# First layer of a convolutional block: 192 channels split 128 + 64 instead of 96 + 96, bias on VectorE, three ring-weight buffers instead of two

### Which function is being tuned?

```python
B, C, H, W = (2, 192, 128, 128)
HID = 4 * C; TDF = 16; HIDT = HID + TDF; KS = 5
...
xn2 = _ln(xs, g2, b2)
h1 = _gelu(xn2 @ fc1_w + fc1_b)
hcat = jnp.concatenate([h1, x_td], axis=-1)
img = hcat.transpose(0, 2, 1).reshape(b, HIDT, h, w)
conv = jax.lax.conv_general_dilated(img, dw_w, window_strides=(1, 1), padding=((KS // 2, KS // 2),) * 2,
                                    dimension_numbers=('NCHW', 'OIHW', 'NCHW'), feature_group_count=HIDT)
conv = _gelu(conv + dw_b[None, :, None, None])
x_ffn = (hcat + conv.reshape(b, HIDT, n).transpose(0, 2, 1)) @ fc2_w + fc2_b
```

### Which lines change?

The scaled weights of the linear layer are stored as 192 plain rows, the bias apart from them. A tile's 192 channels are contracted in one matmul of 128 rows and one of 64; the 64-row parts of two tiles, four tiles apart, lie in rows 0 to 63 and 64 to 127 of the array and write two PSUM banks. A band is loaded by three transfers instead of one. VectorE adds the bias in PSUM before the GELU, in an operation of its own for each band. The rows of ones, and the memsets that write them, are gone. `TB` has three buffers: three groups are loaded at a chunk's start, and each later one three groups ahead instead of two.

```diff
-    d.w1 = t("fc1_scaled", (KC + 1, 2, HID))
+    d.w1 = t("fc1_scaled", (C, HID))
+    d.b1 = t("fc1_bias", (1, HID))
...
-                    nc.vector.tensor_scalar(w1[0:KC, k, :], raw[:, k, :], g2[:, k:k + 1], None, ALU.mult)
-                nc.vector.memset(w1[KC:KC + 1, 0, :], 0.0)
+                    nc.vector.tensor_scalar(w1[:, k, :], raw[:, k, :], g2[:, k:k + 1], None, ALU.mult)
                 ve.wait_ge(s_bias, 1)
                 for o, src in enumerate((pS[0:1, 0:3, :].rearrange("p t m -> p (t m)"), pP[0:1, 0:HID // 2])):
                     half = slice(o * (HID // 2), (o + 1) * (HID // 2))
-                    ins = nc.vector.tensor_tensor(w1[KC:KC + 1, 1, half], src, brow[:, half], ALU.add)
+                    ins = nc.vector.tensor_tensor(w1b[:, half], src, brow[:, half], ALU.add)
...
-        w1c = sb("w1c", [KC + 1, 2, P])
-        xn = sb("xn", [KC + 1, 2, 2, TY * W])
+        HALF = TY * W // 2
+        FEW = C - P
+        w1c = sb("w1c", [P, 2, P])
+        bias = sb("bias", [P, P])
+        xn = sb("xn", [P, 2, 3 * HALF])
         TA = sb("TA", [P, 2, CG, P])
-        TB = sb("TB", [P, 2, CG, P])
+        TB = sb("TB", [P, 3, CG, P])
...
-        b_in = [sem(f"b_in{k}") for k in range(2)]
-        s_ones = sem("s_ones")
+        b_in = [sem(f"b_in{k}") for k in range(3)]
+        b_uses = [len(range(k, GROUPS, 3)) for k in range(3)]
+        s_bias = sem("s_bias")
...
-        xt_v = d.xt.rearrange("b (k p) y t n -> b y p k (t n)", k=2)
+        xt_v = d.xt.rearrange("b c y t n -> b y c (t n)")
 
         def band(slot):
-            if slot < 2:
-                return xn[:, slot, :, :]
-            return g[0:KC + 1, slot - 2, :].rearrange("p (k n) -> p k n", k=2)
+            return xn[:, slot, :] if slot < 2 else g[:, slot - 2, 0:3 * HALF]
...
                 def load_band(j):
-                    sp.dma_start(band(j % 4)[0:KC], xt_v[j // NY, j % NY]).then_inc(xn_in[j % 4], 16)
+                    here, src = band(j % 4), xt_v[j // NY, j % NY]
+                    sp.dma_start(here[:, 0:2 * HALF], src[0:P]).then_inc(xn_in[j % 4], 16)
+                    for u in range(2):
+                        sp.dma_start(here[u * FEW:(u + 1) * FEW, 2 * HALF:3 * HALF],
+                                     src[P:C, u * HALF:(u + 1) * HALF]).then_inc(xn_in[j % 4], 16)
...
                 def load_w1(i):
-                    sp.dma_start(w1c[0:KC, :, :], d.w1[0:KC, :, bass.ds(i * P, P)]).then_inc(w1_in, 16)
-                    sp.dma_start(w1c[KC:KC + 1, :, :], d.w1[KC:KC + 1, :, bass.ds(i * P, P)]).then_inc(w1_in, 16)
+                    some = bass.ds(i * P, P)
+                    sp.dma_start(w1c[:, 0, :], d.w1[0:P, some]).then_inc(w1_in, 16)
+                    for u in range(2):
+                        sp.dma_start(w1c[u * FEW:(u + 1) * FEW, 1, :], d.w1[P:C, some]).then_inc(w1_in, 16)
+                    sp.dma_start(bias[:, :], d.b1[:, some].broadcast_to([P, P])).then_inc(w1_in, 16)
...
+                    for n in range(3):
                         load_weights(TB, d.TB, i * P + n * CG, n, b_in)
...
-                            load_weights(TB, d.TB, i * P + (n + 2) * CG, n % 2, b_in)
+                        if n + 3 < GROUPS:
+                            load_weights(TB, d.TB, i * P + (n + 3) * CG, n % 3, b_in)
...
-                    for slot in range(2):
-                        if i:
-                            gp.wait_ge(g_out[slot], i * (16 * GROUPS // 2) + 16)
-                            nc.gpsimd.memset(band(2 + slot)[KC:KC + 1], 1.0).then_inc(s_ones, 1)
...
                 def hidden(i, j):
                     slot = j % 4
-                    te.wait_ge(xn_in[slot], i * (16 * BANDS // 4) + 16 * (j // 4 + 1))
-                    if j in (2, 3):
-                        te.wait_ge(s_ones, i * 2 + (j - 1))
+                    te.wait_ge(xn_in[slot], i * (48 * BANDS // 4) + 48 * (j // 4 + 1))
                     if j >= 4:
                         te.wait_ge(s_h, i * BANDS + (j - 3))
                     elif j % 2 == 0:
                         te.wait_ge(s_g, i * GROUPS + (j // 2 + 1))
+                    here, bank = band(slot), 2 * (j % 4)
                     for t in range(NX):
-                        for k in range(2):
-                            mm = nc.tensor.matmul(pB[:, 2 * (j % 4) + t // 4, (t % 4) * P:(t % 4 + 1) * P],
-                                                  band(slot)[0:KC + k, k, t * P:(t + 1) * P], w1c[0:KC + k, k, :],
-                                                  start=(k == 0), stop=(k == 1))
+                        nc.tensor.matmul(pB[:, bank + t // 4, (t % 4) * P:(t % 4 + 1) * P], here[:, t * P:(t + 1) * P],
+                                         w1c[:, 0, :], start=(t % 4 == 0), stop=False)
+                    for t in range(NX // 2):
+                        for u in range(2):
+                            few = slice(u * FEW, (u + 1) * FEW)
+                            mm = nc.tensor.matmul(pB[:, bank + u, t * P:(t + 1) * P],
+                                                  here[few, 2 * HALF + t * P:2 * HALF + (t + 1) * P], w1c[few, 1, :],
+                                                  start=False, stop=(t == NX // 2 - 1))
                     mm.then_inc(s_fc1, 1)
...
-                    te.wait_ge(b_in[slot], i * (16 * GROUPS // 2) + 16 * (n // 2 + 1))
+                    te.wait_ge(b_in[n % 3], i * (16 * b_uses[n % 3]) + 16 * (n // 3 + 1))
...
-                            nc.tensor.matmul(cells(out(0), 0, P, NY)[:, :, 0:NY - 1], TB[0:32, slot, chan(0), :],
+                            nc.tensor.matmul(cells(out(0), 0, P, NY)[:, :, 0:NY - 1], TB[0:32, n % 3, chan(0), :],
...
-                    act.wait_ge(s_fc1, i * BANDS + (j + 2))
+                    act.wait_ge(s_bias, i * BANDS + (j + 1))
...
+                def biased(i, j):
+                    ve.wait_ge(s_fc1, i * BANDS + (j + 2))
+                    two = pB[:, 2 * (j % 4):2 * (j % 4) + 2, :].rearrange("p a (t c) -> p (a t) c", c=P)
+                    nc.vector.tensor_tensor(two, two, bias[:, :].unsqueeze(1).to_broadcast([P, NX, P]), ALU.add)\
+                        .then_inc(s_bias, 1)
+
                 with ve.Fori(0, CH) as i:
+                    ve.wait_ge(w1_in, i * 64 + 64)
+                    for j in range(BANDS):
+                        biased(i, j)
                     for n in range(GROUPS):
                         summed(i, n)
...
```

More of the change, by code:

```diff
@@ L142, in phase_tokens @@
         raw = sb("raw", [KC, 2, HID])
-        w1 = sb("w1", [KC + 1, 2, HID])
+        w1 = sb("w1", [KC, 2, HID])
+        w1b = sb("w1b", [1, HID])
         g2 = sb("g2", [KC, 2])
@@ L285, in _ @@
                 sp.wait_ge(s_w1, 1)
-                sp.dma_start(d.w1[0:KC], w1[0:KC, :, :]).then_inc(o_cat, 16)
-                sp.dma_start(d.w1[KC:KC + 1], w1[KC:KC + 1, :, :]).then_inc(o_cat, 16)
+                sp.dma_start(d.w1.rearrange("(k p) n -> p k n", k=2), w1[:, :, :]).then_inc(o_cat, 16)
+                sp.dma_start(d.b1, w1b[:, :]).then_inc(o_cat, 16)
                 sp.wait_ge(s_off, 2)
@@ L1492, in _ @@
                     store(CH, n, n)
-                sp.wait_ge(w1_in, 32 * CH + 32)
+                sp.wait_ge(w1_in, 64 * CH + 64)
                 for k in range(2):
-                    sp.wait_ge(xn_in[k], 16 * (CH * BANDS // 4 + 1))
+                    sp.wait_ge(xn_in[k], 48 * (CH * BANDS // 4 + 1))
                     sp.wait_ge(g_out[k], 16 * (CH * GROUPS // 2 + 2))
@@ L1506, in _ @@
                 nc.gpsimd.memset(h[:, :, NY:SLOTS:PAD], 0.0).then_inc(pads, 1)
-                gp.wait_ge(pads, 1)
-                nc.gpsimd.memset(g[KC:KC + 1, :, :], 1.0).then_inc(s_ones, 2)
                 gp.wait_ge(s_cat, 2)
@@ L1540, in _ @@
                                             ident[:, :]).then_inc(pre_pe, 1)
-                te.wait_ge(cleared, 3)
+                te.wait_ge(cleared, 2)
                 te.wait_ge(s_cat, 2)
@@ L1586, in convolved @@
                             last = r == 3 and u == 1
-                            nc.tensor.matmul(cells(out(0), 0, P, NY)[:, :, 0:NY - 1], TB[0:32, slot, chan(0), :],
+                            nc.tensor.matmul(cells(out(0), 0, P, NY)[:, :, 0:NY - 1], TB[0:32, n % 3, chan(0), :],
                                              cells(h[:, n * CG + chan(0), :], 0, 32)[:, :, 1:NY], start=False, stop=last)
-                            nc.tensor.matmul(out(1), TB[32:56, slot, chan(1), :],
+                            nc.tensor.matmul(out(1), TB[32:56, n % 3, chan(1), :],
                                              cells(side[:, slot, chan(1), :], 32, 56)[:, :, 0:NY], start=False, stop=last)
-                            nc.tensor.matmul(out(2), TB[64:89, slot, chan(2), :],
+                            nc.tensor.matmul(out(2), TB[64:89, n % 3, chan(2), :],
                                              cells(side[:, slot, chan(2), :], 64, 89)[:, :, 0:NY], start=False, stop=last)
```

(5 more changed lines are left out.)

### What does the profiler show before the change?

One profiled execution on the slowest core, in us unless ns is written; L12 is line 12 of the kernel. 1 busy time (PEld: TensorE's weight loads), 2 busy tenths in 40 slices (PEclk: granted clock), 3 DMA queues, 4 the chain that ended last, 5 costly groups with the idle time before them and its releaser, 6 DMA issues. The chain is left out here.

```text
span 7467.8 us, 106440 instructions
## 1 busy us (share of the span) xinstructions
PE 6011.7 (81%) x35950; PEld 4460.6 (60%) x36012; DVE 3464.0 (46%) x8338; ACT 2547.5 (34%) x5429; POOL 1352.5 (18%) x1867
## 2 busy tenths in 40 slices
PE   6775676899999999888899889888889709999029
PEld 4443444677777777768678677677778504566003
DVE  5677776655555555310110101114444327988342
ACT  3443443455555555423233133200000044444103
POOL 0006634750000000110110201103222101111001
PEclk8776667999999999999899899968999859999569
DMA  3332551464344310477877778737887663444779
GB/s 90 93 93 77 155 154 42 132 182 126 111 117 114 111 48 28 129 213 196 241 211 215 219 209 231 217 106 211 217 220 213 167 247 100 112 110 104 240 210 310
DMA packets 994328, 1180.71 MB, mean 158 GB/s; under 512 B 239247, under 2 KB 837604, under 8 KB 970758
## 3 DMA queue, kind: packets, MB, share of 16 engines
q1 hardware_dynamic: 705180, 879.82, 41.0%
q0 software_dynamic: 82016, 214.01, 10.1%
q10 hardware_dynamic: 206858, 83.18, 5.0%
HBM read 732.48 MB, written 504.50 MB: 166 GB/s over the span
## 5 line engine op out<-in xcount | busy, mean ns | idle before, releaser
L1696 DVE TENSOR_TENSOR f_g<-f_g,f_h 128x2048 f32<-128x2048 f32 x98 | 224.7, 2292 | 1630.6 <-ACT f_g L1638 1630.6
L1886 PE MATMUL j_p<-j_w,j_s 128*128 128x192 f32 x3072 | 566.5, 336 | 97.3 <-DMA j_std<-summed_pixels 97.1
L1886 PEld LDWEIGHTS j_p<-j_w,j_s 128*128 128x128 f32 x3072 | 523.6, 196 | 122.9 <-DMA j_std<-summed_pixels 99.9
L1587 PE MATMUL f_pB<-f_h,f_TB 32*128 32x240 f32 x1568 | 477.3, 428 | 136.3 <-DMA f_TB<-ring_weights 79.6
L2333 DVE SCALAR_TENSOR_TENSOR m_pC<-m_u,m_wp,m_pC 128x289 f32<-128x289 f32 (+5 forms) x1120 | 532.1, 553 | 102.0 <-PE m_pC L2249 99.7
L2249 PE MATMUL m_pC<-m_u,m_diag 128*128 128x306 f32 (+4 forms) x1664 | 558.0, 478 | 0.9 <-DVE m_acc L2340 0.9
L1259 DVE TENSOR_REDUCE a_mxs<-a_pS 128x4 f32<-128x1024 f32 x256 | 313.5, 1225 | 522.4 <-PE a_pS L1098 522.4
L1193 ACT ACTIVATE a_eT<-a_pT 128x512 f32<-128x512 f32 x512 | 305.5, 597 | 687.4 <-PE a_pT L1107 687.4
L1414 POOL DMA_DIRECT2D f_side<-f_h x392 | 230.4, 595 | 1530.1 <-ACT f_h L1630 704.5
L1591 PE MATMUL f_pB<-f_side,f_TB 25*128 25x256 f32 x1568 | 502.0, 444 | 0.0
L1589 PE MATMUL f_pB<-f_side,f_TB 24*128 24x256 f32 x1568 | 502.0, 444 | 0.0
(11 more groups left out here) (288 smaller groups left out, 12073.1 us busy)
## 6 DMA issues: line engine op xcount, KB each, us to landing
summed_pixels<-f_g SPq DMA_DIRECT2D x98, 1024.0 KB, 12.1
j_s<-summed_pixels SPq DMA_DIRECT2D x128, 768.0 KB
f_xn<-xhat_tiles SPq DMA_DIRECT2D x98, 768.0 KB, 5.6
f_g<-xhat_tiles SPq DMA_DIRECT2D x96, 768.0 KB, 5.3
tile_weights<-taps_flat SPq DMA_DIRECT2D x128, 392.0 KB, 4.9
f_TA<-tile_weights SPq DMA_DIRECT2D x98, 512.0 KB, 9.8
f_TB<-ring_weights SPq DMA_DIRECT2D x98, 512.0 KB, 11.2
ring_weights<-taps_flat SPq DMA_DIRECT2D x112, 392.0 KB, 4.7
```

What stands on the lines that cost most here:

```text
L1587: nc.tensor.matmul(cells(out(0), 0, P, NY)[:, :, 0:NY - 1], TB[0:32, slot, chan(0), :], cells(h[:, n * CG + chan(0), :], 0, 32)[:, :, 1:NY ...
L1886: nc.tensor.matmul(dst, s[:, n % 2, px, c, b * P:(b + 1) * P], w2[:, c, :], start=(c == 0), stop=False)
```

### How long did it take before?

| | before |
|---|---|
| median of 3 runs | 7457.06 us |
| profiled execution, its own time | 7469.48 us |
| its span | 7467.8 us |
| TensorE (PE) busy | 6011.7 us, 81% |
| VectorE (DVE) busy | 3464.0 us, 46% |
| ScalarE (ACT) busy | 2547.5 us, 34% |
| granted TensorE clock, mean | 0.873 |
| DMA, mean over the span | 158 GB/s |
| the linear layer's matmul instructions, first to last start | 3092.8 to 4708.4 us |
| ScalarE GELU of a band, 128x1024 | 192 of 1926 ns |
| VectorE sum of a group, 128x2048 | 98 of 2292 ns |

### Did it help?

The kernel now needs 1.6% less time.

The changed kernel takes 7337.28 us (median of 4 runs, 7326.79 to 7362.96) against 7459.49 us before (4 runs). The ratio is 0.9841, 95% interval 0.9824 to 0.9857, so about 122 us less. Two kernels of the experiments had one execution each at a granted clock of 0.71 (8379.97 and 8276.73 us); these two are left out of the times given for them.

The account below looks back on a forecast made before the run. The prediction took TensorE to bound the linear layer before and transfers to hold its bands and limit the convolution's gain after. Gains of 80 and 35 us against 19 us of costs gave 96 us less, 7361 us, between 7280 and 7430.

Parts of the forecast that it names:

- the linear layer was TensorE's before: Linear layer: TensorE sets the pace, 3.58 us a band, busy all 40 us; ScalarE needs 1.93 us a band.
- a band would need 12 matmul times, 2.7 us: Linear layer: eight full matmuls plus four side-by-side pairs cut a band from 16 to 12 matmul times, 2.7 us.
- the transfers would hold it at 3.1 us: Linear layer: transfers, busy 0.87 at 219 GB/s, keep a 786 KB band from coming in under about 3.1 us.
- The linear layer's gain, 80 us: Linear layer: 0.45 us less a band for some 180 bands, 80 us.
- The third buffer, 35 us: Convolution: a third buffer removes TensorE's 79.6 us wait for ring matrices; about half comes back as gain, 35 us.
- the transfers limit the convolution: Convolution: transfers are 0.87 busy and ScalarE waits 162.7 us for stores, so only half the removed wait is gained.
- The costs, 19 us: Each chunk: fifth matrix load before band 4, about 2 us, and bias step in the tail, about 1.2 us, six times each.
- The way to a slower kernel: Linear layer: transfer stalls halve the clock for a third of bands, 64 lose 1.8 us each; about 7570 us, slower 0.08.
- The sum: Whole kernel: linear layer's 80 us and buffer's 35 us, against 19 us of costs, make 96 us less, 7361 us.

### Why the time fell, and why the prediction held in size but not in every step

**The main cause is that the small parts of two tiles run side by side in the array.** With the linear layer's part of the change alone (two ring-matrix buffers as before) the kernel took 7360.98 us against 7457.64 us, some 97 of the 122 us; a band of 1,024 pixels fell from 3.57 to 3.07 us. When both 64-row parts lay in the same rows, so that nothing could pair, a band took 3.96 us and the kernel 7530.59 us (1 run), slower than before. The split by itself costs; the pairing pays.

**That the linear layer was TensorE's before: right.** TensorE was busy in all of a 40 us stretch in the middle of the layer, before and after the change.

**That a band would need 12 matmul times, 2.7 us, and that the transfers would hold it at 3.1 us: the number was near by luck, the mechanism wrong.** This is the step that failed. 219 GB/s at a busy share of 0.87 had been read as a limit near 252 GB/s, but the transfers brought 257 GB/s at a share of 0.83, and 276 GB/s at 0.92 in a variant of the full change in which every second band did its 64-row matmuls first. What holds the band at 3.07 us is TensorE itself: 12 matmul times of 0.2233 us (3.573 / 16) make 2.68 us, and the other 0.39 us are two passages a band between matmuls of 128 rows (full height) and of 64 rows (half height), about 0.2 us each. The prediction had no term for them. Three kernels agree on it: 3.96 - 3.57 = 0.39 us for two passages without pairing, 3.07 - 2.68 = 0.39 us with it, and 2.875 - 2.68 = 0.19 us in that variant, which has one passage a band. The Trainium skill says of such a change, in "TensorEngine Tiling (Array Packing)", Tiling Modes: "Changing tiling mode (not just tile) drains the TensorE"; the trace agrees in that each passage costs time, 0.2 us.

**The linear layer's gain, 80 us: measured 90 us.** The prediction took 0.45 us off 180 bands (its own 3.58 and 3.1 us make 0.48). Measured were 0.50 us on the 31 spacings of each of six chunks, 93 us by that count and 90.5 us as the sum of the six stretches of GELUs, from the first start to the last end (712.4 to 621.8 us).

**The third buffer, 35 us: about 10 us alone, about 24 us beside the new linear layer.** With three ring-matrix buffers and nothing else changed the kernel took 7449.92 us against 7457.64 us (ratio 0.9987, 0.9977 to 0.9996). Between the linear layer's part alone and the full change lie 24 us. The two parts alone add up to a ratio of 0.9869 where the full change has 0.9841, a difference within the intervals, so that an interplay is not shown. It was right that TensorE's 79.6 us of waiting for ring matrices would go and that other waits would take its place. It was wrong that half of it would come back as less waiting. In the convolution's first five stretches (16 groups of 8 channels each) TensorE was idle 97.4 us before, 103.4 us with the third buffer alone and 89.1 us with the full change. The gain lies in its busy time, 673.6 us before and about 649 us in both kernels with three buffers, for the same number of matmuls: the mean granted clock was 0.94 to 0.95 instead of 0.91. What raised the clock is not shown.

**That the transfers limit the convolution: right.** With the full change and half of the convolution matrices' bytes left out (1 run), TensorE's idle time in the same five stretches fell from 89.1 to 44.3 us and its busy time from 648.5 to 614.1 us, at a clock of 0.99; the stretches fell from about 147 to 132 us each. Whether the load acts through the stores, the edges or the matrices was not taken apart. That the five stretches gave 33.4 us with the full change, where 35 us were forecast for the buffer, is luck: 6 of them came with the linear layer's part alone.

**The costs, 19 us, for the bias step and for a fifth load of matrices at a chunk's start: one of the two was seen.** The bias step delays the end of each chunk's linear layer: TensorE's wait for the last GELU before the convolution grew from 11.8 to 19.9 us, 1.35 us a chunk where 1.2 were expected, and it stayed at 11.8 us with the third buffer alone. The fifth load of matrices ahead of band 4 left no trace there: in the later five chunks the GELU of that band came 8.9 us later than at the steady spacing, before and after. But the gaps ahead of the next linear layer, 47.8 us in all before, were 43.1 us in all with the linear layer's part alone, 52.5 us with the third buffer alone and 54.1 us with both. So the third buffer lengthened them by 5 to 11 us, on a path that is not shown. The gaps ahead of the convolution shrank by 8.9 us, which has no shown cause.

**The way to a slower kernel** was a granted clock falling to 0.5 in the linear layer from short stalls. The steady bands show neither the stalls nor the fall: the clock is 1.00.

**The sum** was 96 us and the medians fell by 122 us. Between the two profiled executions, 139 us apart, the linear layer's stretches gave 90.5 us and the convolution's 33.4 us; 8.9 us of gaps ahead of the convolution, 2.5 us at the start and about 10 us in phases that the change doesn't touch stood in no term, and the gaps ahead of the linear layer took 6.3 us.

### What carries over to other kernels?

Here a contraction of 192 rows took 3.57 us a band as 96 and 96, 3.96 us as 128 and an unpaired 64, and 3.07 us as 128 and 64s paired in different rows. Count the passages between the two shapes as a term of their own, and put work of one shape together across tiles: in the linear layer's stretches that gave another 30 us. A busy share of transfers read at one layout is no ceiling for another: here it gave 252 GB/s where 276 GB/s were moved. A buffer that removes a wait for data in a stage whose transfers are 0.87 busy mostly moves the wait to another transfer; with half of the matrices' bytes left out the profiled span was 86 us shorter (7328.9 to 7242.9 us), while the third buffer brought 10 to 24 us. And split a gain into the engine's idle time and its busy time before you explain it: this buffer's gain was mostly a higher granted clock.

### What did the runs show of the hardware?

- Going from matmuls of 128 rows to pairs of 64 rows, or back, cost TensorE about 0.2 us at a granted clock of 1.00, with one passage or two a band and with or without a partner in the other half.
- Two float32 matmuls of 64 rows in different halves of the array take the time of one: four pairs took 1.09 us and eight unpaired ones 1.98 us, each with one passage of 0.2 us.
- The convolution's five stretches ran at mean granted clocks of 0.91 to 0.95 with all matrices loaded, and of 0.99 with half of their bytes left out. TensorE's busy time times the clock was 122 to 123 us a stretch in each.
- VectorE adds 1,024 elements per partition in PSUM, in place, in 1,233 ns.
